# An interaction network on 8 cores: the last plain unit of layers 1 and 2 cut from four chunks to three, the fourth made a unit in high and low parts

## The chip, the cores and the metric

The kernel runs on all 8 cores of one Trainium2 chip. Each core works on its own 256 rows of the batch of 2048, and no core waits for another in the middle of the work. The metric is the device time in microseconds (us) of the slowest core.

## What is computed

The reference gathers 39 embeddings of 16 numbers for each row, runs three layers that multiply every field of the input with every field of the layer before and contract the products with a weight matrix, sums over the 16 numbers, and puts a small dense tower behind it:

```
e = stack of 39 table lookups                      # (2048, 39, 16)
h = x = e
for i in 0, 1, 2:
    out = relu(einsum('bfd,bgd,fgs->bsd', x, h, W_i) + b_i)      # s = 128
    h, direct = out[:, :64], out[:, 64:]           # the last layer: direct = out
z = sum over d of concat(direct0, direct1, direct2)              # 256 numbers a row
y = relu(relu([z, dense] @ Wt1 + bt1) @ Wt2 + bt2) @ Wt3
```

All inputs and outputs are float32.

## The kernel before

**Tiles.** A core's 256 rows times 16 numbers are 4096 columns. They are cut into nine tiles: tiles 1 to 7 have 512 columns, tiles 0 and 8 have 256. In each tile the products x[f] * h[g] of a layer lie on the 128 partitions in chunks: 7 chunks for layer 0 and 20 chunks for each of layers 1 and 2 (`CHUNKS`). A chunk is one weight block of 128 x 128 on TensorE (PE), and all chunks of a layer and tile add up in one PSUM bank.

**Units.** `PLAN` groups the chunks of a layer into units, each with a kind. The three kinds are three ways to the same sum:

- "full": VectorE (DVE) writes the product of h and x as float32 into `z_full` (line 565), and PE multiplies it as float32 (line 651). The trace has two matmul records for each chunk.
- "own": DVE writes the product into the PSUM buffer `z_own` (line 565), which has one place (`Z_RING`). ScalarE (ACT) rounds it to the high part `z_hi_own` (line 750), and DVE subtracts the high part from the product and so makes the low part `z_lo_own` (line 367). PE multiplies the high part by the high and by the low part of the weights (two matmuls a chunk, line 640) and the low part by the high part of the weights (one matmul, line 628).
- "pool": the same, but the product lies in `z_pool` in SBUF (three places), and GpSimd (POOL) makes the low part `z_lo_pool`.

The rings matter below. DVE may write `z_own` for a unit only when the low part of the own unit before it has been made (`if n >= Z_RING[kind]`, a wait for `own_lo_made`). And DVE may write `z_lo_own`, which has two places (`LO_RING`), only when PE has used the low part of the own unit two before it: in `make_lo`, `eng.wait_ge(used[kind], n + 1 - LO_RING[kind])`.

**Order of the work.** For each tile j every engine goes through layer 1 of tile j, layer 0 of tile j+1, and layer 2 of tile j (`ORDER`). On DVE (`products`) the low part of an own unit comes one unit late: first the product of the next unit, then the low part (`owed`), so that ACT has time to round. On PE (`contractions`) the high parts go in the order of the units, and the low part of a unit at least three units later (`LO_BEHIND`). What is left comes at the end. On ACT the high parts (`round_z`) alternate with the relu pieces that turn a finished layer into the h of the next one (`finish`, lines 761 and 771). Each layer and tile has nine such pieces: steps 0 to 3 write the first half of h, 4 to 7 the second half, and step 8 the direct part. During layer 2 of tile j, the table `LATE_FINISH` says which pieces follow which split unit: steps 4 to 8 of layer 1 of tile j ("h2") and steps 0 to 8 of layer 0 of tile j+1 ("h1").

In the plan before, layers 1 and 2 have ten units each. Counted from 0, unit 7 is an own unit of two chunks, unit 8 the full unit of four chunks that the change touches, and unit 9 a pool unit of one chunk (layer 1) or two chunks (layer 2). Layer 0 is a pool unit of two chunks, an own unit of two and a full unit of three. The text writes L1, L0 and L2 for the layers.

The embeddings are gathered by POOL, stored to `x_rows` in DRAM, and loaded back by the SP queue in the shapes that the products need, up to three tiles ahead.

Of the kernel before, what the change touches and what calls it, by code (L numbers as in the profile page):

```python
# [70 lines left out]
PLAN = (  # L71
    ((2, "pool"), (2, "own"), (3, "full")),
    ((1, "own"), (2, "pool"), (2, "pool"), (2, "own"), (3, "full"), (2, "pool"), (1, "pool"), (2, "own"),
     (4, "full"), (1, "pool")),
    ((1, "pool"), (2, "pool"), (1, "full"), (2, "pool"), (1, "own"), (3, "full"), (2, "pool"), (2, "own"),
     (4, "full"), (2, "pool")),
    ((2, "full"), (3, "full"), (2, "full")),
)
SPLIT_KINDS = ("pool", "own")
# [13 lines left out]

H1_A, H1_B, X_AGAIN, H2_A, H2_B = range(5)
LATE_FINISH = ((("h2", 4),), (("h2", 5),), (("h2", 6), ("h2", 7)), (("h2", 8), ("h1", 0)),
               (("h1", 1), ("h1", 2)), (("h1", 3), ("h1", 4), ("h1", 5)), (("h1", 6), ("h1", 7), ("h1", 8)))
FINISHES = 2 * QUARTERS + 1


# [822 lines left out]
```

## Time and profile before

| What | us |
| --- | --- |
| Median of 3 runs | 393.24 (392.16 to 393.84) |
| The profiled execution, its own time | 393.87 |
| Span of its slowest core (core 5) | 392.2 |
| Spans of all cores | 381.8 to 392.2 |
| PE, DVE, POOL, ACT busy | 327.6, 281.8, 259.5, 244.8 |
| Mean granted clock of TensorE, core 5 | 0.952 of full speed |

The profile shows the slowest core of one execution. The time of an execution is a little longer than the span between its first and last instruction (here by 1.7 us). The busy shares are averages over a start that is bound by transfers (up to about 97 us), five equal tile periods and more in the middle, and an end. Starts in the timelines are counted from the start of the span.

### The profile page before, as it was taken

How to read it: one execution, taken by the hardware profiler on the slowest of the kernel's cores; microseconds unless marked ns; L12 is line 12 of the kernel's file. 1: busy time of each engine (PE TensorE's matmuls, PEld its weight loads, DVE VectorE, ACT ScalarE, POOL GpSimd, SP SyncE). 2: the span in 40 equal slices, each digit the busy share in tenths (PEclk: the TensorE clock that was granted, in tenths of full speed). 3: DMA queues.
4: the chain of work that ended last, by engine and by line, in shares of the span. 5: the costliest groups of instructions: out<-in, count | busy, mean ns of one | idle time of the engine just before them, and what ended most of it. 6: DMA issues, size and time to landing. Idle time of an engine off the chain costs nothing.

```text
span 392.2 us, 4946 instructions; the slowest of 8 cores (381.8 to 392.2 us)
## 1 busy us (share of the span) xinstructions
PE 327.6 (84%) x1201; PEld 215.1 (55%) x1201; DVE 281.8 (72%) x299; ACT 244.8 (62%) x368; POOL 259.5 (66%) x181
## 2 busy tenths in 40 slices
PE   0054287988899999999999999999999999799997
PEld 0033274755455655565556555655565556468696
DVE  1411386795888978897889798979897988597420
ACT  0610746862886588658865886588658864875722
POOL 4775076779589888987898878765866476447320
PEclk9985596999999999999999999999999999899998
DMA  7664599499749937937193729362923050000000
GB/s 202 172 108 102 140 169 201 42 244 181 148 110 177 186 86 150 213 48 190 38 211 51 176 57 202 50 178 53 200 43 101 16 119 2 0 0 2 2 0 2
DMA packets 22945, 42.89 MB, mean 109 GB/s; under 512 B 15445, under 2 KB 17710, under 8 KB 20818
## 3 DMA queue, kind: packets, MB, share of 16 engines
q1 hardware_dynamic: 17622, 38.33, 46.2%
q0 software_dynamic: 2560, 0.66, 3.2%
q10 hardware_dynamic: 2735, 3.58, 3.2%
q8 instruction: 11, 0.18, 0.2%
q14 instruction: 17, 0.14, 0.1%
HBM read 41.89 MB, written 0.97 MB: 109 GB/s over the span
## 4 chain that ended last, share of the span: by engine, by line
PE 32%; ACT 24%; issue 16%; DMA 12%; DVE 8%; SPq 6%; POOL 1%; ACTq 0%; DVEq 0%; POOLq 0%
PE bank L651 13%; ACT bank L771 11%; PE bank L640 11%; ACT z_hi_pool L750 7%; PE bank L628 6%; DMA x_rows<-embedding_rows 6%; DVE z_pool L565 5%; DMA x_pairs<-x_rows 4%; ACT z_hi_own L750 3%; SPq L452 2%; ACT direct L761 2%; DMA embedding_rows<-in_tables,table_row 2%; SPq L458 2%; PE bank L687 1%; DVE z_own L565 1%
## 5 line engine op out<-in xcount | busy, mean ns | idle before, releaser
L367 POOL TENSOR_TENSOR z_lo_pool<-z_pool,z_hi_pool 128x1024 fp32r<-128x1024 f32 (+4 forms) x96 | 182.0, 1902 | 84.6 <-ACT z_hi_pool L750 72.0
L651 PE MATMUL bank<-z_full,w_full 128*128 128x512 f32 (+6 forms) x318 | 133.7, 557 | 0.0
L750 ACT ACTIVATE z_hi_pool<-z_pool 128x1024 fp32r<-128x1024 f32 (+4 forms) x98 | 83.5, 861 | 75.1 <-DVE z_pool L565 72.6
L771 ACT ACTIVATE bank<-bank,b 32x512 f32<-32x512 f32 (+1 forms) x144 | 86.1, 598 | 35.5 <-remote 19.4
L565 DVE TENSOR_TENSOR z_pool<-x_wide,bank 128x1024 f32<-128x1024 f32 (+2 forms) x90 | 84.2, 952 | 19.3 <-ACT bank L771 19.3
L404 POOL DMA_INDIRECT embedding_rows<-in_tables,table_row x80 | 76.9, 961 | 29.8 <-DVE z_lo_pool L367 14.1
L651 PEld LDWEIGHTS bank<-z_full,w_full 128*128 128x128 f32 (+3 forms) x318 | 60.5, 193 | 46.2 <-issue 41.4
L640 PE MATMUL bank<-z_hi_pool,w_hi 128*128 128x512 f32 (+5 forms) x169 | 72.7, 434 | 15.0 <-ACT z_hi_pool L750 14.0
L565 DVE TENSOR_TENSOR z_full<-x_wide,bank 128x1536 f32<-128x1536 f32 (+5 forms) x45 | 70.6, 1569 | 3.0 <-PE bank L651 3.0
L367 DVE TENSOR_TENSOR z_lo_own<-z_own,z_hi_own 128x1024 fp32r<-128x1024 f32 (+4 forms) x53 | 50.3, 949 | 30.1 <-ACT z_hi_own L750 29.7
L640 PE MATMUL bank<-z_hi_pool,w_lo 128*128 128x512 f32 (+5 forms) x169 | 62.7, 375 | 0.0
L628 PE MATMUL bank<-z_lo_pool,w_hi 128*128 128x512 f32 (+5 forms) x169 | 60.5, 426 | 1.0 <-POOL z_lo_pool L367 1.0
L640 PE MATMUL bank<-z_hi_own,w_hi 128*128 128x512 f32 (+3 forms) x88 | 35.2, 403 | 20.8 <-ACT z_hi_own L750 20.8
L640 PEld LDWEIGHTS bank<-z_hi_pool,w_hi 128*128 128x128 f32 (+2 forms) x169 | 32.5, 192 | 35.4 <-issue 31.3
L750 ACT ACTIVATE z_hi_own<-z_own 128x1024 fp32r<-128x1024 f32 (+4 forms) x53 | 42.6, 804 | 8.4 <-DVE z_own L565 6.9
L565 DVE TENSOR_TENSOR z_own<-x_wide,bank 128x1024 f32<-128x1024 f32 (+2 forms) x45 | 41.1, 913 | 9.3 <-ACT bank L771 9.3
L628 PEld LDWEIGHTS bank<-z_lo_pool,w_hi 128*128 128x128 f32 (+2 forms) x169 | 31.3, 189 | 15.6 <-issue 11.4
L640 PEld LDWEIGHTS bank<-z_hi_pool,w_lo 128*128 128x128 f32 (+2 forms) x169 | 32.8, 194 | 7.9 <-issue 3.8
L640 PEld LDWEIGHTS bank<-z_hi_own,w_hi 128*128 128x128 f32 (+1 forms) x88 | 17.1, 194 | 32.2 <-issue 30.1
L640 PE MATMUL bank<-z_hi_own,w_lo 128*128 128x512 f32 (+3 forms) x88 | 33.1, 379 | 0.0
L628 PE MATMUL bank<-z_lo_own,w_hi 128*128 128x512 f32 (+3 forms) x88 | 26.8, 370 | 0.0
L565 DVE TENSOR_TENSOR z_full<-x_pairs,bank 117x1536 f32<-117x1536 f32 (+2 forms) x11 | 15.5, 1408 | 11.6 <-DMA x_pairs<-x_rows 9.7
(38 smaller groups left out, 158.5 us busy)
## 6 DMA issues: line engine op xcount, KB each, us to landing
x_wide<-x_rows SPq DMA_DIRECT2D x28, 640.0 KB
x_pairs<-x_rows SPq DMA_DIRECT2D x21, 390.0 KB
x_pairs<-x_rows SPq DMA_DIRECT2D x21, 156.0 KB
top<-in_W ACTq DMA_DIRECT2D x2, 1280.0 KB
x_base<-x_rows SPq DMA_DIRECT2D x21, 78.0 KB
embedding_rows<-in_tables,table_row POOLq DMA_INDIRECT x80
x_wide<-x_rows SPq DMA_DIRECT2D x4, 320.0 KB
x_pairs<-x_rows SPq DMA_DIRECT2D x6, 195.0 KB
```

Of the source, the lines that this page charges most:

```text
L367: eng.tensor_tensor(lo[r], z_of(kind, n)[r, m, cols], hi[r].bitcast(F32), ALU.subtract).then_inc(lo_made[kind], 1)
L404: pool.indirect_dma_start(out=rows[:, j % AHEAD, g * DIM:(g + 1) * DIM], out_offset=None, in_=t["tables"], in_offset=bass.IndirectOffsetOn ...
L452: sp.dma_start(chunks_of(x_pairs, j, c0, c1)[g * FIELDS:(g + 1) * FIELDS], window(j, shift(0, g), [[COLS[j], FIELDS]], c0, c1)).then_inc(d ...
L458: sp.dma_start(wide_of(j, t0, t1)[q * QUARTER:(q + 1) * QUARTER], window(j, q * X_SLOTS, [[0, QUARTER]], t0, t1)).then_inc(done, 16)
L565: nc.vector.tensor_tensor(out, fields, by, ALU.mult).then_inc(made[kind], 1)
L628: ins = nc.tensor.matmul(acc[:, cols], w_of[r, w, :], z[r, c - c0, :], start=False, stop=(final and c == c1 - 1))
L640: nc.tensor.matmul(acc[:, cols], part[layer][r, w, :], z_hi[kind][r, n % HI_RING[kind], c - c0, cols], start=(c == 0 and part is w_hi), st ...
L651: ins = nc.tensor.matmul(acc[:, cols], w_of, z_full[r, n % FULL_RING, c - c0, cols], start=(c == 0), stop=(final and c == c1 - 1))
L687: ins = nc.tensor.matmul(top2_bank[m][:, cols], wt2[:, k, m * P:(m + 1) * P], act1[:, k, cols], start=(k == 0), stop=(k == steps - 1))
L750: nc.scalar.activation(z_hi[kind][r, n % HI_RING[kind], m, 0:COLS[j]], z_of(kind, n)[r, m, 0:COLS[j]], ACT.Copy).then_inc(hi_made[kind], 1)
L761: nc.scalar.activation(direct01[half, j % 2, cols], acc[HALF:P, cols], ACT.Relu, bias=bias[HALF:P, :]).then_inc(done, 1)
L771: nc.scalar.activation(h[q * QUARTER:(q + 1) * QUARTER, cols], acc[src, cols], ACT.Relu, bias=bias[src, :]).then_inc(done, 1)
```

## The change

In layers 1 and 2, unit 8 keeps three of its four chunks. The fourth becomes the new unit 9, of kind "own", and the pool unit behind it becomes unit 10. Since layer 2 has eight split units now instead of seven, `LATE_FINISH` gets an eighth entry: step 8 of "h1" moves from behind unit 9 to behind unit 10.

```
@@ PLAN
     ((1, "own"), (2, "pool"), (2, "pool"), (2, "own"), (3, "full"), (2, "pool"), (1, "pool"), (2, "own"),
-     (4, "full"), (1, "pool")),
+     (3, "full"), (1, "own"), (1, "pool")),
     ((1, "pool"), (2, "pool"), (1, "full"), (2, "pool"), (1, "own"), (3, "full"), (2, "pool"), (2, "own"),
-     (4, "full"), (2, "pool")),
+     (3, "full"), (1, "own"), (2, "pool")),
@@ LATE_FINISH
-               (("h1", 1), ("h1", 2)), (("h1", 3), ("h1", 4), ("h1", 5)), (("h1", 6), ("h1", 7), ("h1", 8)))
+               (("h1", 1), ("h1", 2)), (("h1", 3), ("h1", 4), ("h1", 5)), (("h1", 6), ("h1", 7)), (("h1", 8),))
```

What moves is best seen at the passage from the end of L2 of a tile to the start of L1 of the next. On DVE, from the product of unit 7 of L2 on (128x1024 into `z_own`), to the product of unit 2 of the next L1, it stood before:

```order
L565 TENSOR_TENSOR z_own<-x_wide,bank 128x1024 [waits own_lo_made]
L565 TENSOR_TENSOR z_full<-x_wide,bank 128x2048 [waits full_products_used]
L367 TENSOR_TENSOR z_lo_own<-z_own,z_hi_own 128x1024 [waits own_hi_made,own_products_used]
L565 TENSOR_TENSOR z_pool<-x_wide,bank 128x1024 [waits pool_lo_made]
L573 TENSOR_REDUCE tower<-direct 128x32 [waits layer0_out,layer1_out]
L565 TENSOR_TENSOR z_own<-x_wide,bank 128x512 [waits x_wide_loaded1,layer0_out,own_lo_made]
L565 TENSOR_TENSOR z_pool<-x_wide,bank 128x1024 [waits pool_lo_made]
L367 TENSOR_TENSOR z_lo_own<-z_own,z_hi_own 128x512 [waits own_hi_made,own_products_used]
L565 TENSOR_TENSOR z_pool<-x_wide,bank 128x1024 [waits pool_lo_made]
```

and now, at the same place:

```order
L565 TENSOR_TENSOR z_own<-x_wide,bank 128x1024 [waits own_lo_made]
L565 TENSOR_TENSOR z_full<-x_wide,bank 128x1536 [waits full_products_used]
L367 TENSOR_TENSOR z_lo_own<-z_own,z_hi_own 128x1024 [waits own_hi_made,own_products_used]
L565 TENSOR_TENSOR z_own<-x_wide,bank 128x512 [waits own_lo_made]
L565 TENSOR_TENSOR z_pool<-x_wide,bank 128x1024 [waits pool_lo_made]
L367 TENSOR_TENSOR z_lo_own<-z_own,z_hi_own 128x512 [waits own_hi_made,own_products_used]
L573 TENSOR_REDUCE tower<-direct 128x32 [waits layer0_out,layer1_out]
L565 TENSOR_TENSOR z_own<-x_wide,bank 128x512 [waits x_wide_loaded1,layer0_out,own_lo_made]
L565 TENSOR_TENSOR z_pool<-x_wide,bank 128x1024 [waits pool_lo_made]
L367 TENSOR_TENSOR z_lo_own<-z_own,z_hi_own 128x512 [waits own_hi_made,own_products_used]
L565 TENSOR_TENSOR z_pool<-x_wide,bank 128x1024 [waits pool_lo_made]
```

The new unit's product (128x512) stands directly behind the low part of unit 7, for which it waits, and its own low part comes before the sum.

On PE, the end of the same L2, from the full unit 8 on, stood before:

```order
L651 MATMUL bank<-z_full,w_full 128x512 [waits full_products_made]
L651 MATMUL bank<-z_full,w_full 128x512 x3
L640 MATMUL bank<-z_hi_pool,w_hi 128x512 [waits pool_hi_made]
L640 MATMUL bank<-z_hi_pool,w_lo 128x512
L640 MATMUL bank<-z_hi_pool,w_hi 128x512
L640 MATMUL bank<-z_hi_pool,w_lo 128x512
L628 MATMUL bank<-z_lo_pool,w_hi 128x512 [waits pool_lo_made]
L628 MATMUL bank<-z_lo_pool,w_hi 128x512
L628 MATMUL bank<-z_lo_own,w_hi 128x512 [waits own_lo_made]
L628 MATMUL bank<-z_lo_own,w_hi 128x512
L628 MATMUL bank<-z_lo_pool,w_hi 128x512 [waits pool_lo_made]
L628 MATMUL bank<-z_lo_pool,w_hi 128x512
```

and now (two more rows of `z_lo_pool` follow, the low part of unit 10):

```order
L651 MATMUL bank<-z_full,w_full 128x512 x2
L640 MATMUL bank<-z_hi_own,w_hi 128x512 [waits own_hi_made]
L640 MATMUL bank<-z_hi_own,w_lo 128x512
L628 MATMUL bank<-z_lo_pool,w_hi 128x512 [waits pool_lo_made]
L628 MATMUL bank<-z_lo_pool,w_hi 128x512
L640 MATMUL bank<-z_hi_pool,w_hi 128x512 [waits pool_hi_made]
L640 MATMUL bank<-z_hi_pool,w_lo 128x512
L640 MATMUL bank<-z_hi_pool,w_hi 128x512
L640 MATMUL bank<-z_hi_pool,w_lo 128x512
L628 MATMUL bank<-z_lo_own,w_hi 128x512 [waits own_lo_made]
L628 MATMUL bank<-z_lo_own,w_hi 128x512
L628 MATMUL bank<-z_lo_own,w_hi 128x512 [waits own_lo_made]
```

The low part of unit 7 (the pair of `z_lo_own`) comes behind the high part of the last pool unit in both.

On ACT, from the high part of unit 7 of L2 to that of unit 0 of the next L1 (128x512 `z_hi_own`), it stood before:

```order
L750 ACTIVATE z_hi_own<-z_own 128x1024 [waits own_products_made,own_products_used]
L771 ACTIVATE bank<-bank,b 32x512
L771 ACTIVATE bank<-bank,b 32x512 [waits full_products_made]
L771 ACTIVATE bank<-bank,b 32x512
L750 ACTIVATE z_hi_pool<-z_pool 128x1024 [waits pool_products_made,pool_products_used]
L771 ACTIVATE bank<-bank,b 32x512 x2
L761 ACTIVATE direct<-bank,b 64x512 [waits tower_sums0]
L750 ACTIVATE z_hi_own<-z_own 128x512 [waits own_products_made,own_products_used]
```

and now:

```order
L750 ACTIVATE z_hi_own<-z_own 128x1024 [waits own_products_made,own_products_used]
L771 ACTIVATE bank<-bank,b 32x512
L771 ACTIVATE bank<-bank,b 32x512 [waits full_products_made]
L771 ACTIVATE bank<-bank,b 32x512
L750 ACTIVATE z_hi_own<-z_own 128x512 [waits own_products_made,own_products_used]
L771 ACTIVATE bank<-bank,b 32x512 x2
L750 ACTIVATE z_hi_pool<-z_pool 128x1024 [waits pool_products_made,pool_products_used]
L761 ACTIVATE direct<-bank,b 64x512 [waits tower_sums0]
L750 ACTIVATE z_hi_own<-z_own 128x512 [waits own_products_made,own_products_used]
```

The high part of the last pool unit now stands behind steps 6 and 7 of "h1", where it stood ahead of them.

## Rows read from the trace of the kernel before

**Rows 1.** The page, busy time of each engine and its share of the span.

```profile
PE 327.6 (84%) x1201; PEld 215.1 (55%) x1201; DVE 281.8 (72%) x299; ACT 244.8 (62%) x368; POOL 259.5 (66%) x181
```

**Rows 2.** Windows: length, busy (x count) of PE, PEld, DVE, ACT, POOL, PEclk, DMA.

```profile
120.43:159.56 39.13, 36.77 (x125) 22.66 (x124) 33.81 (x31) 28.28 (x38) 32.60 (x22) 1.00 0.75 151
...
276.92:316.04 39.12, 36.75 (x125) 22.65 (x124) 33.81 (x31) 28.27 (x38) 23.90 (x12) 1.00 0.44 97
```

**Rows 3.** Timeline of PE: start us, busy us, operation [idle before it <- releaser].

```profile
215.72 0.40 PE L628 MATMUL bank<-z_lo_pool,w_hi 96*128 96x512 f32 x1
...
222.41 0.47 PE L640 MATMUL bank<-z_hi_pool,w_hi 128*128 128x512 f32 x1 [0.49 <-ACT z_hi_pool L750]
...
223.41 1.02 PE L651 MATMUL bank<-z_full,w_full 128*128 128x512 f32 x2
...
232.85 3.59 PE L651 MATMUL bank<-z_full,w_full 128*128 128x512 f32 x8
...
241.22 0.47 PE L640 MATMUL bank<-z_hi_pool,w_hi 128*128 128x512 f32 x1 [0.95 <-ACT z_hi_pool L750]
```

**Rows 4.** Timeline of DVE, the ends of L1 and L2 of one tile.

```profile
207.47 2.28 DVE L565 TENSOR_TENSOR z_full<-x_wide,bank 128x2048 f32<-128x2048 f32 x1
...
212.53 1.22 DVE L565 TENSOR_TENSOR z_own<-x_pairs,bank 117x1024 f32<-117x1024 f32 x1
...
219.04 1.82 DVE L565 TENSOR_TENSOR z_pool<-x_wide,bank 128x512 f32<-128x512 f32 x2 [1.91 <-ACT bank L771]
...
231.64 1.23 DVE L367 TENSOR_TENSOR z_lo_own<-z_own,z_hi_own 128x1024 fp32r<-128x1024 f32 x1 [0.33 <-ACT z_hi_own L750]
232.78 1.21 DVE L565 TENSOR_TENSOR z_pool<-x_wide,bank 128x1024 f32<-128x1024 f32 x1
...
234.50 0.68 DVE L565 TENSOR_TENSOR z_own<-x_wide,bank 128x512 f32<-128x512 f32 x1
...
238.05 0.69 DVE L367 TENSOR_TENSOR z_lo_own<-z_own,z_hi_own 128x512 fp32r<-128x512 f32 x1 [1.74 <-ACT z_hi_own L750]
238.66 1.21 DVE L565 TENSOR_TENSOR z_pool<-x_wide,bank 128x1024 f32<-128x1024 f32 x1
```

**Rows 5.** Timeline of ACT, the same stretches.

```profile
208.11 1.01 ACT L750 ACTIVATE z_hi_own<-z_own 128x1024 fp32r<-128x1024 f32 x1
...
216.21 2.65 ACT L771 ACTIVATE bank<-bank,b 32x512 f32<-32x512 f32 x4 [1.29 <-PE bank L628]
...
231.49 1.99 ACT L771 ACTIVATE bank<-bank,b 32x512 f32<-32x512 f32 x3
234.14 1.06 ACT L750 ACTIVATE z_hi_pool<-z_pool 128x1024 fp32r<-128x1024 f32 x1 [0.66 <-DVE z_pool L565]
235.22 1.32 ACT L771 ACTIVATE bank<-bank,b 32x512 f32<-32x512 f32 x2
236.57 0.69 ACT L761 ACTIVATE direct<-bank,b 64x512 f32<-64x512 f32 x1
237.28 0.60 ACT L750 ACTIVATE z_hi_own<-z_own 128x512 fp32r<-128x512 f32 x1
```

**Rows 6.** The chain that ended last, PE's pieces: start us, us, what.

```profile
209.91 0.91 PE bank L640 x4
210.82 3.43 PE bank L651 x8
```

**Rows 7.** Timeline of POOL: the low part of L2's last pool unit.

```profile
235.40 2.39 POOL L367 TENSOR_TENSOR z_lo_pool<-z_pool,z_hi_pool 128x1024 fp32r<-128x1024 f32 x1 [1.69 <-ACT z_hi_pool L750]
```

**Rows 8.** Timeline of DVE: the first product bound by a transfer, and tile 8's L1.

```profile
96.58 1.23 DVE L565 TENSOR_TENSOR z_own<-x_pairs,bank 117x1024 f32<-117x1024 f32 x1 [4.22 <-DMA x_pairs<-x_rows]
...
354.14 0.42 DVE L367 TENSOR_TENSOR z_lo_own<-z_own,z_hi_own 128x256 fp32r<-128x256 f32 x1 [1.68 <-ACT z_hi_own L750]
```

**Rows 9.** Windows at the start of L2 of tile 7, columns as in rows 2.

```profile
336.00:339.00 3.00, 0.93 (x4) 0.32 (x3) 2.58 (x4) 1.94 (x4) 0.91 (x1) 1.00 0.00 0
...
341.00:344.00 3.00, 3.00 (x7) 1.68 (x6) 1.70 (x2) 2.90 (x5) 3.00 (x2) 0.50 0.00 0
```

## The prediction, made before the changed kernel ran

> **What bounds the kernel now.** I read the page first, then the windows by tile, then the chain that ended last, and last the timelines of all engines over one tile period.
>
> PE is the busiest engine at 84% of the span [rows 1], so PE is where one would look first. The windows show five periods of 39.1 us from 120.43 to 316.04, alike to 0.02 us, with PE busy for 36.8, DVE for 33.8 and ACT for 28.3, at full clock [rows 2]. So the middle is a fixed loop, and every microsecond lost or won in it counts once per tile. PE is not what closes this loop: at 241.22 it starts unit 2 of L1 after 0.95 us of idleness, released by a high part from ACT [rows 3]. Followed back, that high part waits for DVE's product at 238.66, which stands behind the low part of unit 0 at 238.05. That one had waited 1.74 us for ACT's high part of unit 0 at 237.28 [rows 4, 5]. So from the start of L2 to here, ACT and DVE hand work to each other and set the pace. From 241.22 to the end of L1, PE sets it. At the start of the next L2 the relu pieces of ACT do (216.21, then DVE at 219.04) [rows 4, 5].
>
> Up to DVE's product at 96.58, which waited 4.22 us for a transfer, the start hangs on loads [rows 8]. I take it as unchanged.
>
> **What PE saves.** A full chunk costs PE two halves at 3.43 / 8 = 0.43 us, so 0.86. A split chunk costs three matmuls at 0.91 / 4 = 0.23, so 0.68 [rows 6]. That is 0.17 saved per unit and tile, 0.34 per tile of 512 columns, half of that in the two small tiles.
>
> **What DVE and ACT pay.** A product of one chunk is busy 0.68, a low part 0.69 [rows 4], and the next instruction starts 0.09 before the end (231.64 + 1.23 against 232.78), so each costs about 0.60. The shorter full product gives about 0.53 back, so DVE works some 0.67 more per unit. ACT works 0.62 more. As busy time these would fit into the idle time: DVE waits 1.74 and 1.91 us, ACT 0.66 and 1.29 [rows 4, 5]. What matters is the order. Two handovers are needed throughout: from the end of a DVE or ACT instruction to the start of what it releases passes 0.15 to 0.17 us (233.99 to 234.14, 237.88 to 238.05), and from the start of PE's last matmul to ACT 0.49 (215.72 to 216.21) [rows 3 to 5].
>
> **From L2 to the next L1.** The new product of unit 9 needs `z_own` free, that is the low part of unit 7, the instruction straight ahead of it. This part was followed by a product into another buffer. No row of before has DVE waiting for its own last instruction. One bound is no wait at all, the usual start 1.14 after 231.64. The other is the end plus a handover, 232.87 + 0.15 = 233.02, 0.24 later. I take the second, since every semaphore handover in the rows costs that. The Trainium skill, page Perfetto Trace Analysis, section Per-engine timelines, says that a DVE instruction sends its semaphore only once its write is acknowledged, which is the end that the profile shows. By that the first bound falls, and the sum below would be at least 3.7 instead of 2.6. The overlap of 0.09 between unrelated instructions agrees with it.
>
> Now step by step, in the old clock of rows 4 and 5:
> - DVE's product of unit 9 ends at 233.02 + 0.68 = 233.70. ACT, free since 233.48, rounds it from 233.85 to 234.45, and goes on at 234.47.
> - Steps 6 and 7 of "h1" follow now, ahead of the last pool unit's high part: 1.35, so 235.82.
> - The high part of unit 10: 1.06, so 236.88. It was 235.20 before.
> - PE may start unit 10 at 237.03. It got there at 232.85 + 2.57 + 0.46 + 0.46 = 236.34, so it idles 0.7. Four matmuls take 1.00 (222.41 to 223.41) [rows 3], and the low part of unit 7 starts at 238.03, its second matmul at 238.26.
> - DVE's low part of unit 0 of the next L1 needs one of two places. The own unit two before it used to be unit 4 of L2, long done. Now unit 9 lies between, and it is unit 7. So it starts at 238.26 + 0.49 = 238.75 instead of 238.05: **0.70 late**. The product of unit 2 stands right behind it, and PE at 241.22 with that.
>
> If PE had read unit 7 earlier, ACT would decide: direct piece from 236.90, high part of unit 0 from 237.61, DVE at 238.38, 0.33 late.
>
> POOL gets the high part of unit 10 1.7 us later and ends its low part at 239.5 instead of 237.8 [rows 7]. PE waits for it at the end of L2, but then only 0.46 + 0.46 + 0.91 of work stand before unit 2, due at 241.9. So 241.5 is in time, with 0.4 of cover. If that is gone, it adds to the 0.70.
>
> **From L1 to L2.** DVE's low part of unit 7 can start at 208.11 + 1.01 + 0.17 = 209.29. The product of unit 9 follows at 210.66, ACT rounds it from 211.49, and DVE's low part of it starts at 212.26. Unit 10's product lies beside this. L0's pool product comes at 212.86, its own product at 214.00 (before: 212.53), ACT's high part from 215.37, and ACT's first relu piece of L1 at 216.39 instead of 216.21: **0.18 late**. PE would have allowed 216.04, so its 0.17 is lost. With no self-wait of DVE it is 0.06 early. POOL has no unit more, and the sum of layer 2 still fits ahead of 219.04.
>
> **The sum.** The first passage occurs six times between full tiles (into L1 of tiles 2 to 7): 6 x 0.70 = 4.2. The second counts five times (tiles 2 to 6): 5 x 0.18 = 0.9. In tile 7, L0 of tile 8 is half as wide, and PE ends L1, so -0.17. For the end I bound: only PE's savings, -0.5, and one more late low part (354.14, [rows 8]), +0.8. I take +0.2, as PE runs without a gap there. Weights made in parts, two small instructions more on ACT and on DVE, fall in the start that waits for loads: nothing, or 0.6 if that cover were gone. No transfer is added. Together **+5.3 us**: 399.2 for the profiled execution (393.87), which was 0.6 above the median, so **398.5** against 393.24. With no self-wait it is 6 x 0.46 - 5 x 0.06 + 0.1 = +2.6, 395.8. The upper end is +0.6 at the end of the program and 0.2 more per passage, 400.3.
>
> **Rivals.**
> - *The two-place ring does not bind* (chance 0.13): PE reads unit 7's low part early enough, and ACT's order sets 0.33. Then 6 x 0.33 + 0.9 + 0.2 = +3.1, 396.3. Against it: PE's order puts it behind unit 10's high part.
> - *Both waits are covered* (0.12): no self-wait and no ring wait leave 0.09 per passage and -0.06 at L1's end: about +0.3, 393.5. For it: DVE's 1.74 us of idleness.
> - *PE's saving arrives* (0.09): faster. Here PE closes the loop, and 0.17 per unit comes off: 2 x (7 x 0.17 + 2 x 0.09) = 2.7, 390.5. For it: PE at 84%. Against it: the gap of 0.95 at 241.22. It decides only where the product at 238.66 comes early enough to close that gap, and all additions push it the other way.
> - *The clock falls* (0.04): the added gaps of PE at L2's end are followed by half clock. After PE was busy 0.93 of 3.00 us, three microseconds at 0.50 followed [rows 9], 1.5 us of lost work. In six passages that is 9, so 407.5. Against it: in the loop the clock stays 1.00 [rows 2], and I expect PE still busy some 60% of that stretch. The Trainium skill, page TensorE: Matmul & The Clock Gate, Part 1, says that the clock of an idle PE is gated to half rate and freed by activity. The rows agree.
> - *The forecast* (0.62): 395.8 to 400.3.
>
> **The numbers.** A difference of 0.5% (2 us) is about what a measurement of this kernel can tell from no change. Slower by more: the forecast but for its low edge (0.60), the first rival (0.12), the clock (0.04), so 0.76. Within: 0.15. Faster: 0.09. The range for 8 in 10 is 393.5 to 400.3. It leaves out the faster case, the clock and half of the covered one.
>
> **What would show it.** Tile periods of 40.0 us instead of 39.12. DVE's product of unit 9 starting 0.15 after the end of the low part ahead of it. DVE's low part of unit 0 released by PE, not by ACT. PE idle 0.7 ahead of unit 10 in L2. ACT's relu pieces of L1 starting without idleness. A period at or under 39.1, or PE starting unit 2 without a gap, would prove me wrong.

## The result and the profile after

The changed kernel takes 400.85 us (median of 7 runs) against 395.38 of the kernel before in the same comparison (7 runs). The ratio is 1.0127, interval 1.007 to 1.0185, so the change makes the kernel slower by about 5 us. Some executions are in a slow state, in which the cores of one half of the chip lag; medians here are over all executions, ratios and intervals over the fast ones alone, and the tenth experiment has no ratio, as only two of its seven executions (386.09 and 389.83) are fast ones. The forecast was a ratio of 1.0134 (398.5 / 393.24). The kernel before itself measured 2.1 higher here than in the three runs that the forecast started from, and the median of 400.85 lies just above the upper end of the range, 400.3.

The profiled execution took 397.0 (span of core 3: 395.4). The cores' starts spread (the first L2 of a full tile starts at 90 to 102 us), so one execution's span says less than the same stretch on all cores. The mean span of the eight cores went from 387.0 to 391.8. In the tables below, a **period** is the time between DVE's starts of L2 in two successive full tiles, and the **end** is the time from its start of L2 of tile 7 to the core's last instruction. Both are medians over the eight cores of one execution (for the period, of all five periods of all cores).

| | before | after |
| --- | --- | --- |
| start to L2 of tile 1 (mean over cores) | 95.9 | 95.2 |
| one of the five periods | 39.09 | 39.81 |
| the sixth period | 39.11 | 39.60 |
| end | 56.4 | 58.1 |

The loop lost 5 x 0.72 + 0.49 = 4.1 us and the end 1.7. The start differs by 0.7 the other way, less than it differs between cores. That leaves 5.1, where the mean span rose by 4.8.

The page of after, busy time of each engine:

```profile
PE 327.5 (83%) x1219; PEld 217.4 (55%) x1219; DVE 296.6 (75%) x337; ACT 254.0 (64%) x388; POOL 259.7 (66%) x181
```

Against [rows 1], DVE is 14.8 us busier and ACT 9.2, and PE's busy time is unchanged although its work got shorter. The profile models the ends of matmuls, which is probably why its busy time doesn't show a saving of 0.17 in a unit. The windows of core 3 (length, busy time of PE, PEld, DVE, ACT, POOL, granted clock, DMA):

```profile
138.92:178.73 39.81, 36.79 (x126) 22.95 (x126) 35.51 (x36) 29.34 (x39) 32.65 (x22) 1.00 0.58 122
```

This period is 39.81 long at full clock, where [rows 2] had 39.13 and 39.12. DVE has 1.7 us more work in it, and 4.3 of idle time left. So no engine became full: the order costs the time.

**From L2 to the next L1.** DVE of core 3:

```profile
231.14 1.23 DVE L367 TENSOR_TENSOR z_lo_own<-z_own,z_hi_own 128x1024 fp32r<-128x1024 f32 x1 [0.87 <-ACT z_hi_own L750]
232.47 0.70 DVE L565 TENSOR_TENSOR z_own<-x_wide,bank 128x512 f32<-128x512 f32 x1
...
238.23 0.69 DVE L367 TENSOR_TENSOR z_lo_own<-z_own,z_hi_own 128x512 fp32r<-128x512 f32 x1 [1.02 <-PE bank L628]
...
350.20 1.23 DVE L367 TENSOR_TENSOR z_lo_own<-z_own,z_hi_own 128x1024 fp32r<-128x1024 f32 x1 [0.44 <-ACT z_hi_own L750]
...
357.21 0.42 DVE L367 TENSOR_TENSOR z_lo_own<-z_own,z_hi_own 128x256 fp32r<-128x256 f32 x1 [1.74 <-PE bank L628]
```

ACT of core 3, the same stretch:

```profile
233.31 0.60 ACT L750 ACTIVATE z_hi_own<-z_own 128x512 fp32r<-128x512 f32 x1 [0.33 <-DVE z_own L565]
233.94 1.32 ACT L771 ACTIVATE bank<-bank,b 32x512 f32<-32x512 f32 x2
235.28 1.06 ACT L750 ACTIVATE z_hi_pool<-z_pool 128x1024 fp32r<-128x1024 f32 x1
236.36 0.69 ACT L761 ACTIVATE direct<-bank,b 64x512 f32<-64x512 f32 x1
237.07 0.60 ACT L750 ACTIVATE z_hi_own<-z_own 128x512 fp32r<-128x512 f32 x1
```

PE of core 3, the same stretch:

```profile
236.48 0.47 PE L640 MATMUL bank<-z_hi_pool,w_hi 128*128 128x512 f32 x1 [0.48 <-ACT z_hi_pool L750]
...
237.49 0.86 PE L628 MATMUL bank<-z_lo_own,w_hi 128*128 128x512 f32 x3
239.09 0.70 PE L628 MATMUL bank<-z_lo_pool,w_hi 128*128 128x512 f32 x2 [0.73 <-POOL z_lo_pool L367]
...
241.40 0.47 PE L640 MATMUL bank<-z_hi_pool,w_hi 128*128 128x512 f32 x1 [0.25 <-ACT z_hi_pool L750]
```

Read down: the low part of unit 7 ends at 232.37, and the product of unit 9 starts 0.10 behind that end. ACT rounds it, does steps 6 and 7 of "h1", and only then the high part of unit 10, so PE idles 0.48. PE then reads unit 7's low part (two of the three `z_lo_own` matmuls from 237.49). DVE's low part of unit 0 of the next L1 was ready on ACT's side at 237.67 but starts at 238.23, released by PE. In [rows 4] ACT released it. From low part to low part this is 7.09 against 6.41: **0.68 late**. POOL keeps PE waiting until 239.09, as the prediction feared, but unit 2 at 241.40 still waits for ACT, so this wait is covered.

**From L1 to L2.** ACT and DVE of core 3 against [rows 4, 5]. ACT:

```profile
214.81 1.03 ACT L750 ACTIVATE z_hi_own<-z_own 117x1024 fp32r<-117x1024 f32 x1
215.73 2.64 ACT L771 ACTIVATE bank<-bank,b 32x512 f32<-32x512 f32 x4
```

ACT's relu pieces start without idleness, as forecast. From the product of unit 2 (199.02) to DVE's start of L2 (218.54) pass 19.52 us, against 19.49 before (199.55 to 219.04): 0.03 late, not 0.18.

### The profile page after: what moved, and what is told of

Its sections match the earlier page's. It is cut to its first block, busy times and chain, and to the rows that moved or that the text cites. A ratio compares the mean times of both kernels' runs of the same rounds, so it can differ in the third digit from the quotient of the medians.

```text
span 395.4 us, 5168 instructions; the slowest of 8 cores (385.4 to 395.4 us)
## 1 busy us (share of the span) xinstructions
PE 327.5 (83%) x1219; PEld 217.4 (55%) x1219; DVE 296.6 (75%) x337; ACT 254.0 (64%) x388; POOL 259.7 (66%) x181
## 4 chain that ended last, share of the span: by engine, by line
ACT 26%; DVE 21%; issue 18%; PE 13%; DMA 12%; SPq 7%; POOL 1%; DVEq 1%; ACTq 1%; POOLq 0%
ACT bank L771 12%; ACT z_hi_pool L750 9%; DVE z_pool L565 7%; ACT z_hi_own L750 5%; DMA x_rows<-embedding_rows 5%; DVE z_own L565 5%; DVE z_lo_own L367 5%; PE bank L640 5%; DVE z_full L565 4%; DMA x_pairs<-x_rows 4%; PE bank L651 3%; PE bank L628 3%; SPq L452 2%; DMA embedding_rows<-in_tables,table_row 2%; SPq L458 2%
## 5 line engine op out<-in xcount | busy, mean ns | idle before, releaser
L651 PE MATMUL bank<-z_full,w_full 128*128 128x512 f32 (+6 forms) x282 | 120.2, 559 | 0.0
L367 DVE TENSOR_TENSOR z_lo_own<-z_own,z_hi_own 128x1024 fp32r<-128x1024 f32 (+4 forms) x71 | 61.7, 870 | 35.1 <-ACT z_hi_own L750 25.0
L651 PEld LDWEIGHTS bank<-z_full,w_full 128*128 128x128 f32 (+3 forms) x282 | 54.1, 195 | 39.2 <-issue 34.4
L750 ACT ACTIVATE z_hi_own<-z_own 128x1024 fp32r<-128x1024 f32 (+4 forms) x71 | 52.5, 739 | 27.4 <-DVE z_own L565 25.6
L565 DVE TENSOR_TENSOR z_full<-x_wide,bank 128x1536 f32<-128x1536 f32 (+3 forms) x45 | 62.1, 1380 | 1.9 <-PE bank L651 1.9
L565 DVE TENSOR_TENSOR z_own<-x_wide,bank 128x512 f32<-128x512 f32 (+2 forms) x63 | 52.6, 835 | 11.2 <-ACT bank L771 9.4
L640 PE MATMUL bank<-z_hi_own,w_hi 128*128 128x512 f32 (+3 forms) x106 | 44.5, 422 | 17.6 <-ACT z_hi_own L750 17.6
L640 PE MATMUL bank<-z_hi_own,w_lo 128*128 128x512 f32 (+3 forms) x106 | 39.5, 375 | 0.0
L640 PEld LDWEIGHTS bank<-z_hi_own,w_hi 128*128 128x128 f32 (+1 forms) x106 | 20.3, 191 | 30.7 <-issue 28.2
L628 PE MATMUL bank<-z_lo_own,w_hi 128*128 128x512 f32 (+3 forms) x106 | 30.7, 371 | 0.0
```

The lines of the kernel that those rows point to most:

```text
L367: eng.tensor_tensor(lo[r], z_of(kind, n)[r, m, cols], hi[r].bitcast(F32), ALU.subtract).then_inc(lo_made[kind], 1)
L565: nc.vector.tensor_tensor(out, fields, by, ALU.mult).then_inc(made[kind], 1)
L628: ins = nc.tensor.matmul(acc[:, cols], w_of[r, w, :], z[r, c - c0, :], start=False, stop=(final and c == c1 - 1))
L640: nc.tensor.matmul(acc[:, cols], part[layer][r, w, :], z_hi[kind][r, n % HI_RING[kind], c - c0, cols], start=(c == 0 and part is w_hi), st ...
L651: ins = nc.tensor.matmul(acc[:, cols], w_of, z_full[r, n % FULL_RING, c - c0, cols], start=(c == 0), stop=(final and c == c1 - 1))
L750: nc.scalar.activation(z_hi[kind][r, n % HI_RING[kind], m, 0:COLS[j]], z_of(kind, n)[r, m, 0:COLS[j]], ACT.Copy).then_inc(hi_made[kind], 1)
```

## The experiments

### 1 to 4: which part of the change costs what

The first takes away the two-place ring of `z_lo_own`:

```
-LO_RING = {"pool": 3, "own": 2}
+LO_RING = {"pool": 3, "own": 3}
```

> The changed kernel with three places instead of two in the ring of the own low parts (z_lo_own). If the wait of DVE's low part of unit 0 of L1 for PE's use of unit 7's low part is what sets the passage from L2 to L1, the low part starts when ACT's high part of unit 0 is there: in the changed kernel that ends at 237.67, so 237.84 instead of 238.23, and the tile period falls from 39.81 to 39.42, with PE ready for unit 2 at the same time (241.0). Rival (the later rounding on ACT and DVE's added work set it, the ring only happens to end at the same time): the period stays within 0.1 of 39.81.

Measured: 39.42, and DVE's low part of unit 0 is released by ACT (core 7):

```profile
239.25 0.69 DVE L367 TENSOR_TENSOR z_lo_own<-z_own,z_hi_own 128x512 fp32r<-128x512 f32 x1 [0.64 <-ACT z_hi_own L750]
```

The ring costs 0.39 a tile. From low part to low part the passage now takes 6.71, which is 0.30 more than before: that part is ACT's, which has one rounding more ahead of the high part of unit 0.

The second and third make the change in one layer only. Layer 1 alone:

```
 PLAN, layer 2
-     (3, "full"), (1, "own"), (2, "pool")),
+     (4, "full"), (2, "pool")),
 LATE_FINISH as before
```

> The kernel before with the change in layer 1 alone. Theory: layer 1's part costs the period 0.03 us (L2 starts 19.52 after the product of unit 2 of L1 instead of 19.49), so 39.15 against 39.12. Rival (as I forecast, 0.18 per tile from ACT): 39.30. Rival (PE's saving counts in L1): 38.95.

Measured: 39.12. Layer 2 alone (layer 1 back to `(4, "full"), (1, "pool")`):

> The kernel before with the change in layer 2 and the relu pieces alone. Theory: the whole loss of the loop is here, 0.68 per period, so 39.80 against 39.12, and DVE's low part of unit 0 of L1 is released by PE. Rival (both layers share the loss): 39.3 to 39.6. If the end of the program (from the start of L2 of tile 7 on) is longer by over 1 us as in the changed kernel, that belongs to layer 2 as well.

Measured: 39.78 in four of the five periods. The other, that of tile 4, is 40.15 on all cores; see the last section. So the whole loss of the loop belongs to layer 2. The sixth period, which ends with L1 of tile 7, is where PE ends L1, and there layer 1's part saves: 38.91 against 39.11 of before, and 39.60 against the 39.78 of layer 2 alone.

The fourth gives PE the high part of unit 10 earlier, ahead of steps 6 and 7:

```
-               ..., (("h1", 3), ("h1", 4), ("h1", 5)), (("h1", 6), ("h1", 7)), (("h1", 8),))
+               ..., (("h1", 3), ("h1", 4), ("h1", 5)), (), (("h1", 6), ("h1", 7), ("h1", 8)))
```

> The changed kernel with ACT's relu pieces 6 and 7 of layer 0 behind the high part of unit 10 of L2 instead of ahead of it. PE then reads unit 7's low part about 0.8 us earlier, so the ring no longer binds. But ACT waits some 0.5 for unit 10's product, and the high part of unit 0 of the next L1 comes at 237.6 instead of 237.07; DVE's low part of unit 0 would start at 238.35, released by ACT: period 39.93, a little worse than 39.81. Rival (the ring wait is the cause and undoing it brings the time back): 39.2.

Measured: 39.92, a little slower than the change itself. ACT now waits for DVE twice before it gets to the pieces (core 5):

```profile
234.59 0.60 ACT L750 ACTIVATE z_hi_own<-z_own 128x512 fp32r<-128x512 f32 x1 [0.34 <-DVE z_own L565]
235.71 1.06 ACT L750 ACTIVATE z_hi_pool<-z_pool 128x1024 fp32r<-128x1024 f32 x1 [0.52 <-DVE z_pool L565]
...
238.85 0.60 ACT L750 ACTIVATE z_hi_own<-z_own 128x512 fp32r<-128x512 f32 x1
```

DVE's low part then starts at 239.62, released by ACT. PE reads unit 7 0.7 earlier than in the changed kernel, the ring doesn't bind, and the passage is still no shorter: ACT is the second limit right behind the ring.

| | period | sixth | end | one execution |
| --- | --- | --- | --- | --- |
| before | 39.09 | 39.11 | 56.4 | |
| after | 39.81 | 39.60 | 58.1 | 397.0 |
| ring of 3 | 39.42 | 39.22 | 57.3 | 398.8 |
| layer 1 alone | 39.12 | 38.91 | 56.3 | 392.3 |
| layer 2 alone | 39.78 | 39.78 | 57.9 | 400.3 |
| unit 10 first | 39.92 | 39.70 | 57.8 | 398.6 |

The kernel before took 395.5 on the same chip in one run. Single times of the kernel before spread by 4 us in one comparison and by 8 in another, which is why the periods carry the argument and not the last column.

### 5: the fourth chunk as a pool unit

The new unit of both layers becomes `(1, "pool")`, so that neither `z_own` nor `z_lo_own` is touched by it.

> The changed kernel with the new unit of one chunk of kind pool instead of own: PE's and ACT's work and all orders stay, but its low part is POOL's, its product goes to z_pool, and no own unit is added. Theory: the two waits of the own kind go (DVE for its own last low part, and the ring of two places), so DVE's low part of unit 0 of L1 is again released by ACT, only some 0.1 later than before. Left is POOL: 1.3 us more at the end of L1, where PE needs its last low part. Period 39.1 to 39.6, I take 39.4. Rival (any cut of unit 8 costs the 0.7, because ACT rounds a piece more): 39.8.

Measured: the five periods are 39.47, 39.59, 39.47, 39.41 and 39.04 (medians over the cores), the sixth is 39.04 too, and the end 57.3. The mean of the five, 39.4, is what I took as likely, but no single number describes this loop. In the first periods DVE waits for POOL's ring instead, and at the end of the fifth for ACT as before (core 7):

```profile
212.49 1.22 DVE L565 TENSOR_TENSOR z_pool<-x_pairs,bank 117x1024 f32<-117x1024 f32 x1 [0.45 <-POOL z_lo_pool L367]
...
219.63 1.82 DVE L565 TENSOR_TENSOR z_pool<-x_wide,bank 128x512 f32<-128x512 f32 x2 [1.36 <-POOL z_lo_pool L367]
...
298.14 1.82 DVE L565 TENSOR_TENSOR z_pool<-x_wide,bank 128x512 f32<-128x512 f32 x2 [0.96 <-ACT bank L771]
```

I had priced the own ring away and forgotten that a pool unit brings its own. POOL is the slowest maker of low parts (2.40 us for 1024 columns against DVE's 1.23) and gathers the embeddings besides, so its ring closes first: on core 7 it is busy for 35.1 of 39.6 us in the second period. Towards the end of the gathers it is busy for 28.4 in the fifth. There nothing waits for its ring, and the period is 39.04, no longer than the 39.09 of the kernel before. (The fourth holds one of the delays of the last section, 0.37.)

This is the clearest test of the cause. PE and ACT have the same added work as in the changed kernel, the two waits of the own kind are gone, and so is the loss. DVE also makes one low part less, about 0.60, but it has idle time there either way (1.27 here, 0.64 with the ring of three). The passage from low part to low part takes 6.53 against 6.41 before, about the 0.1 that was expected, and L2 starts 19.32 after the product of unit 2 instead of 19.49, so PE's saving arrives there. The product behind unit 7's low part starts 1.15 after it (232.59 to 233.74), the usual distance, where it is 1.33 in the changed kernel. The rival of 39.8, that any cut of unit 8 costs the 0.7, is refuted.

### 6 to 8: is it ACT's chain that sets the passage?

If the chain of ACT from the last units of L2 to the high part of unit 0 sets the pace, then taking pieces out of it must speed up even the kernel before, by nearly the length of a piece. Step 8 of "h1" makes no part of h, and step 7 the last part that L1 uses, so they can follow the first split units of the next L1:

```
 kernel before
-               ..., (("h1", 6), ("h1", 7), ("h1", 8)))
+               ..., (("h1", 6), ("h1", 7)))
+LATE_H1 = {1: (8,)}
 ACT, layer 1, behind the high part of split unit i
+                    for step in LATE_H1.get(i, ()) if j else ():
+                        finish(j, 0, step)
```

That is the sixth. In the seventh the last entry of the first table holds step 6 alone, and `LATE_H1` is `{0: (7,), 1: (8,)}`.

> The kernel before with ACT's piece 8 of layer 0 moved from the end of L2 to behind the high part of unit 1 of the next L1. If ACT's queue ahead of the high part of unit 0 sets the loop, that high part starts at 236.57 instead of 237.28 (before's clock), and the period falls by 0.71 to 38.41, PE's gap before unit 2 shrinking from 0.95 to about 0.55 (with its other gaps unchanged). Rival (PE or DVE closes the loop): 38.9 to 39.1.

Measured: 38.38. The profiled execution took 389.47; the only other one took 417.15.

> The kernel before with pieces 7 and 8 moved into the next L1, behind the high parts of units 0 and 1. The low part of unit 0 can start at 236.66, 1.39 earlier. Then piece 8 holds ACT's high part of unit 2 to 238.95, and PE starts unit 2 at 240.16 instead of 241.22: period 38.06, PE's gap there at most 0.2. Six periods and the end: 6 to 7 us less than before, a ratio of about 0.984. Rival (as in the run before, another engine takes over): 38.4.

Measured: 38.02. The time is 390.05 (4 runs) against 395.58, ratio 0.9897 with an interval of 0.9766 to 1.0028, so by these runs alone it can't be told from no change. PE has no gap ahead of unit 2 any more, and at the start of L2 it is PE that ACT waits for (core 5; lines below 565 stand one lower in these kernels):

```profile
214.45 1.98 ACT L772 ACTIVATE bank<-bank,b 32x512 f32<-32x512 f32 x3 [1.52 <-PE bank L629]
```

The eighth moves the same two pieces in the changed kernel, with unit 10 first as in the fourth (`..., (), (("h1", 6),))`).

> The changed kernel with the same move of pieces 7 and 8, and unit 10's high part ahead of piece 6. If the change could gain where PE closes the loop (the rival on PE's saving), this must be at or under the period of the kernel before with the same move, 37.7 to 38.1. My theory: unit 9's waits stay in the way. The ring binds again (PE's use of unit 7's low part frees DVE at 237.48 instead of 238.23), PE starts unit 2 at 240.66 in the changed kernel's clock: period 39.07, 1.0 more than without the change.

Measured: 39.09, and the low part of unit 0 is released by PE, though with only 0.30 of waiting (core 5):

```profile
238.66 0.69 DVE L368 TENSOR_TENSOR z_lo_own<-z_own,z_hi_own 128x512 fp32r<-128x512 f32 x1 [0.30 <-PE bank L629]
```

Its time is 396.73 (10 runs) against 395.58, ratio 1.0055, interval 1.0005 to 1.0104. With ACT's chain shortened the changed kernel is 1.07 a tile behind the kernel before with the same cure (39.09 against 38.02), more than the 0.72 without it. So the change costs more, not less, once ACT is out of the way. The ring is the smaller part of that. From low part to low part the passage takes 6.37 against 5.02 in the seventh, 1.35 more, and the wait for PE is 0.30 of it. The other 1.05 is DVE's own work: the product and the low part of unit 9 and the wait between them no longer fit into its idle time. L1, where PE closed the loop in the seventh, gives 0.28 back (19.52 from the product of unit 2 to L2, against 19.80).

### 9 and 10: where PE's saving arrives

The ninth is the seventh once more, with more rounds; the tenth adds layer 1's part of the change to it.

```
 kernel of experiment 7
-     (4, "full"), (1, "pool")),
+     (3, "full"), (1, "own"), (1, "pool")),
```

> The kernel before with pieces 7 and 8 late, once more and timed in more rounds. Period 38.02 again, 6.5 us less over the six periods, ratio 0.982 to 0.987. If the ratio's interval reaches 1, the gain in the middle is given back in the start or the end.

Measured: period 38.02, time 389.91 (6 runs) against 394.97, ratio 0.9885, interval 0.982 to 0.995. The gain is real, but smaller than the 0.982 to 0.987 that I expected: 5.1 us and not 6.5.

> The same, with layer 1 of the change (unit 8 cut, the new own unit 9) and layer 2 as before. With pieces 7 and 8 late, PE closes the loop from unit 2 of L1 to L1's end: L2 now starts 19.81 after the product of unit 2, where ACT and DVE alone would allow 19.5. If PE's saving arrives where PE closes the loop, L1 ends 0.17 earlier and the period is 37.85. If the added unit costs what it saves here too (as in the loop of before, where layer 1's part changed the period by 0.03), it is 38.0 to 38.1.

Measured: period 37.83, end 56.4, and 387.04 us (7 runs, 385.27 to 389.83) against 394.97 (11 runs, none under 393.33). That is 7.9 us less than before, 2.0%, and the two sets of runs don't overlap, though no interval can be given for it. It is also under every run of the change (397.0 at the least), so this version beats both kernels. PE's saving per unit (0.17) arrives here, as 38.02 to 37.83. ACT and PE of core 7:

```profile
210.90 1.03 ACT L751 ACTIVATE z_hi_own<-z_own 117x1024 fp32r<-117x1024 f32 x1
211.82 2.65 ACT L772 ACTIVATE bank<-bank,b 32x512 f32<-32x512 f32 x4
...
211.34 0.39 PE L629 MATMUL bank<-z_lo_pool,w_hi 96*128 96x512 f32 x1
```

The last row is PE's last matmul of L1. Counted from DVE's product of unit 2 (195.02) it starts at 16.32, against 16.47 in the ninth (194.00 to 210.47): 0.15 of the 0.19. ACT no longer waits for PE as it did in the seventh (1.52 of idleness), but that is mostly because its own chain got longer: its high part of L0's own unit comes 15.88 after that product instead of 14.43. PE would release the relu pieces at 211.34 + 0.49 = 211.83, and ACT is ready for them at 211.82. So a further saving on PE alone should bring little here, which was not tried.

## The end of the program

The term that was most off is the end: forecast +0.2, measured +1.7. The end can be cut at three of DVE's low parts: unit 4 (128x512) and unit 7 (128x1024) of L2 of tile 7, and unit 0 (128x256) of L1 of tile 8. Medians over the cores:

| | L2 start to unit 4 | to unit 7 | to unit 0 of L1 | to the last instruction |
| --- | --- | --- | --- | --- |
| before | 7.10 | 5.06 | 5.55 | 38.69 |
| after | 7.39 | 5.05 | 7.50 | 37.96 |
| ring of 3 | 7.38 | 5.05 | 5.85 | 39.04 |
| layer 1 alone | 7.11 | 5.06 | 5.54 | 38.62 |

The third column is the ring once more: +1.95, of which 1.65 go with a ring of three. In the loop the same stretch rose by 0.68 only. Two things make it larger here. Before, ACT reached unit 0 sooner, since the pieces of tile 8's L0 have 256 columns (5.55 against 6.41 in the loop), while PE's work ahead of unit 7's low part is as wide as ever. And PE comes late on most cores: it starts L2 of tile 7 after idleness, and on seven of the eight cores the granted clock falls to about half for a while, as in [rows 9]. Core 0 of after, windows of 3 us:

```profile
335.00:338.00 3.00, 0.71 (x2) 0.30 (x2) 3.00 (x5) 2.33 (x3) 1.28 (x1) 0.89 0.01 3
338.00:341.00 3.00, 2.88 (x7) 2.01 (x7) 2.29 (x3) 2.92 (x4) 2.82 (x2) 0.50 0.00 0
341.00:344.00 3.00, 3.00 (x8) 2.00 (x7) 2.13 (x3) 1.95 (x5) 1.88 (x1) 0.50 0.00 0
344.00:347.00 3.00, 3.00 (x10) 1.65 (x9) 2.56 (x3) 2.92 (x5) 1.90 (x1) 0.97 0.00 0
```

Here PE ran at 0.50, the 1.2 GHz of its two levels, for 6 us, then worked off its backlog without a gap, and DVE of the same core waited for it:

```profile
346.92 1.23 DVE L367 TENSOR_TENSOR z_lo_own<-z_own,z_hi_own 128x1024 fp32r<-128x1024 f32 x1 [0.44 <-ACT z_hi_own L750]
...
355.14 0.42 DVE L367 TENSOR_TENSOR z_lo_own<-z_own,z_hi_own 128x256 fp32r<-128x256 f32 x1 [2.68 <-PE bank L628]
```

That is 8.22 from low part to low part. On core 3 the half clock lasted shorter (0.64 and 0.79 in the same place), and it is 7.01 (350.20 to 357.21 above). The eight cores fall into these two groups, 6.7 to 7.0 and 8.0 to 8.2.

Core 4 tells the two causes apart. Its clock did not fall at all, in any window from 326 to 350, and DVE still waited for PE:

```profile
329.00:332.00 3.00, 0.71 (x2) 0.30 (x2) 3.00 (x4) 2.13 (x3) 1.29 (x1) 1.00 0.01 3
332.00:335.00 3.00, 2.66 (x10) 1.85 (x11) 2.52 (x3) 2.90 (x5) 2.60 (x2) 1.00 0.00 0
...
347.80 0.42 DVE L367 TENSOR_TENSOR z_lo_own<-z_own,z_hi_own 128x256 fp32r<-128x256 f32 x1 [1.39 <-PE bank L628]
```

From its low part of unit 7 at 341.14 that is 6.66. So 1.11 of the loss is there at full clock (6.66 against 5.55). The ring of three shows 5.85, so 0.30 of it is ACT's and 0.81 the ring's. The half clock adds more on the other cores, 1.56 on core 0. In the kernel before all eight cores show 5.55, whatever their clock did: nobody waited for PE's backlog there. The two-place ring made DVE a waiter on it.

Part of it comes back (38.69 to 37.96), probably because behind this point PE has a backlog to work off anyway; no run tests that. With the ring of three the end is 57.3, so the ring nets 0.8 of the 1.7. The first column gives 0.3, and it is not the units: it rises in after, in the ring of three, with unit 10 first, in the fifth and in the eighth, and not with either layer alone. It is described below. The rest, some 0.6, was not taken apart. It is smaller than the spread of the last column between cores, which is 1.0 in after (37.60 to 38.61) and 3.2 before (38.06 to 41.27).

## Why the prediction was right in the loop and missed the time

- **The time: outside the range.** 400.85 lies above 400.3. Two things that the prediction fixed were off. The first is the step called "For the end": +0.2, measured +1.7. The second is the start of the sum, the 393.24 of three runs: the kernel before stood at 395.38 in the larger comparison, 2.1 higher. The upper end of 400.3 was only 1.8 above the forecast. It took in the unknown costs of the change, and not that the median of three runs may be 2 us off. The same +5.3 on 395.38 gives 400.7.
- **The sum: near the mark partly by luck.** The terms as written are 4.2 + 0.9 - 0.17 + 0.2 = 5.1; the +5.3 leaves out the -0.17. Measured are 4.1 in the loop and 1.7 in the end, together 5.8. The difference of the times is 5.5 by the medians and 5.0 by the ratio (2.8 to 7.3 by its interval). The loop was forecast 0.8 too high and the end 1.5 too low, and the two errors nearly cancel.
- **The end: this step failed.** I took +0.2, "as PE runs without a gap there". That no gap shows is what makes it costly: PE without a gap is PE with a backlog, and the ring now hands that backlog to DVE. The other bound, the 0.8 of one more late low part [rows 8], was closer, and it too was too small for that place (1.95, of which 0.7 came back). The passage into L1 of tile 8 has ACT's pieces at half width and PE's work of tile 7 at full width, which costs 1.11 even on the core whose clock stays full, and I had not walked it step by step as the others.
- **The mechanism from L2 to L1: right.** Forecast 0.70, measured 0.68, with the releaser that was named (PE, not ACT). The steps between hold too. The low part of unit 7 starts 0.50 earlier in the clock of after (231.14 for 231.64), and so counted the forecast had ACT's rounding of unit 9 at 233.35 (measured 233.31), the high part of unit 10 at 235.32 (235.28), PE's start of it at 236.53 (236.48) and DVE's low part at 238.25 (238.23). PE's idle time reads 0.48 and not 0.7, since the profile counts it from the modelled end of the matmul before. The second limit, ACT at 0.33 late, showed as 0.30 with the ring of three.
- **The self-wait: right in kind, 0.05 too long.** The product started 0.10 behind the end of the low part in both pairs of rows above (231.14 + 1.23 = 232.37 to 232.47; 350.20 + 1.23 = 351.43, and the product at 351.53), where unrelated pairs overlap by 0.09. The Trainium skill, page Perfetto Trace Analysis, section Per-engine timelines, says that the semaphore is sent at the acknowledged write, the end in the profile, and these rows agree. The branch without a self-wait (+2.6) is refuted.
- **From L1 to L2: oversized.** Forecast 0.18, measured 0.03. The self-wait was 0.05 shorter, and ACT's first relu piece came 0.92 behind its own-unit rounding (214.81 to 215.73) where I took 1.02. Layer 1 alone bears it out: 39.12 against 39.09.
- **The loop: 4.1 instead of 4.9.** Nearly all of the difference is the L1 term, five times 0.15. The third term, -0.17 in tile 7, came: 0.68 - 0.17 is 0.51, measured 0.49.
- **The rivals.** "The ring does not bind" is refuted by the releaser, "both waits are covered" by the 39.81, and "the clock falls" by the granted clock of 1.00 in the loop, though the clock came in through the end. "PE's saving arrives" is false for this kernel. It was held back and not absent: it shows in the sixth period, in the late periods of the fifth experiment and in the tenth.

## What to carry to other kernels

A new unit between others does not only cost its own instructions: in a ring of n places it pulls the use that the next unit waits for one unit nearer, and across the boundary between two layers that use can be one which has just been made late. Price the ring from its consumer: who reads the place, how late it runs, and whether its backlog gets a waiter that it never had. Before work is taken off the busiest engine, find the stretch in which that engine closes the loop, and move the change to it: the same edit costs 0.7 a tile in layer 2 and saves 0.19 in layer 1 once ACT's chain is shortened.

## What the runs showed of the hardware

- **Short delays at a fixed place of the program.** In L2 of tile 7 of after, ACT's first high part starts 1.12 us behind the start of DVE's product for it (337.76 to 338.88 on core 3), where it was 0.83 before (336.42 to 337.25 on core 5), while DVE goes on at its usual distance. All eight cores show it (7.10 to 7.39 in the table above), and so do five programs (after, ring of three, unit 10 first, the fifth, the eighth). With layer 2 alone and in the fifth a delay of 0.37 stands in L2 of tile 4, on all cores; there it is DVE's low part that starts 0.54 behind the end of ACT's high part instead of 0.17. Layer 2 alone has one more, 0.34 ahead of unit 7's low part in tile 7. Since the delays are the same on all cores and move with the program, they may hang on where an instruction falls in the program. What they are was not tried.
- **DVE waiting for itself** costs 0.10 behind the end, 0.19 against an unrelated successor, less than a handover between engines (0.15 to 0.17 behind the end).
- **The half clock after idleness** differs at the same place of the same program between the cores of one execution. PE was busy for 0.71 of 3.00 us on cores 0, 3 and 4 alike. Then core 0 had two windows at 0.50, core 3 had 0.64 and 0.79, and core 4 stayed at 1.00.
